# Loading a stage's weights during the stage before it, in a four-layer graph network on one core

**Profiler page.** One profiled execution on the slowest core, in us unless ns is written; L12 is line 12 of the kernel. 1 busy time (PEld: TensorE's weight loads), 2 busy tenths in 40 slices (PEclk: granted clock), 3 DMA queues, 4 the chain that ended last, 5 costly groups with the idle time before them and its releaser, 6 DMA issues. The chain is left out here.

```text
span 2631.8 us, 39619 instructions
## 1 busy us (share of the span) xinstructions
PE 1987.8 (76%) x7874; PEld 1191.0 (45%) x7875; DVE 1423.0 (54%) x3379; ACT 831.4 (32%) x2050; POOL 882.6 (34%) x989
## 2 busy tenths in 40 slices
PE   5570089596698798976579999999996697634683
PEld 2220033253354443443258888888885353322341
DVE  5764477364200466851267777777775473310554
ACT  0210034200210102641167777777774002101000
POOL 0287065174000465620043333333330000066571
PEclk9795599798799899988789999999998798855796
DMA  1110365265200475633144444444441650010462
GB/s 51 58 40 7 104 190 172 70 181 159 114 0 3 146 207 154 197 77 128 61 140 139 140 142 137 138 142 142 142 141 52 225 187 0 32 25 6 126 173 72
DMA packets 137100, 290.92 MB, mean 111 GB/s; under 512 B 43594, under 2 KB 51376, under 8 KB 136397
## 3 DMA queue, kind: packets, MB, share of 16 engines
q0 software_dynamic: 60352, 183.84, 24.9%
q1 hardware_dynamic: 73644, 102.70, 12.0%
q10 hardware_dynamic: 3040, 3.65, 0.5%
HBM read 249.82 MB, written 40.20 MB: 110 GB/s over the span
## 5 line engine op out<-in xcount | busy, mean ns | idle before, releaser
L1018 PE MATMUL psum<-gb,oh 128*128 128x512 f32 x504 | 286.3, 659 | 0.0
L713 POOL COPY idx<-srcI 128x6 int32 (+1 forms) x84 | 20.8, 248 | 756.0 <-POOLq L221 319.2
L1541 ACT ACTIVATE units<-psum,bkvc,gkvc 128x128 f32<-128x128 f32 x672 | 239.6, 445 | 0.8 <-PE psum L1495 0.8
L1428 POOL DMA_INDIRECT qg<-d_tq,idx x84 | 79.3, 945 | 347.9 <-DVE lg L1601 346.6
L720 POOL DMA_INDIRECT gb<-d_ts,idx x168 | 159.8, 951 | 66.8 <-issue 40.2
L995 DVE TENSOR_TENSOR gb<-gb,wt 128x512 f32<-128x512 f32 x252 | 172.6, 685 | 0.1
L1297 PE MATMUL psum<-msgs,marks 128*128 128x512 f32 x336 | 167.7, 623 | 5.1 <-DVE msgs L1258 4.1
L993 DVE TENSOR_SCALAR oh<-lane,dloc 128x128 f32<-128x128 f32 x252 | 74.8, 297 | 175.8 <-PE psum L1018 71.5
L1015 PEld LDWEIGHTS psum<-wt,oh 128*128 128x128 f32 x504 | 93.3, 197 | 135.2 <-issue 133.9
L1533 ACT ACTIVATE hid<-hid,nb,rs 128x512 f32<-128x512 f32 x168 | 128.0, 809 | 53.1 <-DVE nb L1580 53.1
L1214 ACT ACTIVATE msgs<-t,srt 128x128 f32<-128x128 f32 x252 | 78.2, 388 | 200.1 <-DVE t L1242 192.7
(11 more groups left out here) (323 smaller groups left out, 4372.5 us busy)
## 6 DMA issues: line engine op xcount, KB each, us to landing
d_vd<-vout SPq DMA_DIRECT2D x84, 256.0 KB, 2.5
gb<-d_vd SPq DMA_DIRECT2D x21, 1024.0 KB, 5.5
W<-in_L_gnn_W SPq DMA_DIRECT2D x2, 4096.0 KB, 19.9
spread<-d_dlocd SPq DMA_DIRECT2D x6, 896.0 KB, 4.2
h3r<-d_h3d SPq DMA_DIRECT2D x84, 64.0 KB, 3.3
Wqkv<-in_L_gnn_Wqkv SPq DMA_DIRECT2D x1, 3072.0 KB
d_h3d<-h SPq DMA_DIRECT2D x21, 128.0 KB
gb<-d_ts,idx POOLq DMA_INDIRECT x168, 4.0
```

The source lines that it names most:

```text
L1018: pe.matmul(e.acc[:, bass.ds(blk * D, D)], e.oh[:, u, :], e.gb2[:, u, :], start=False, stop=True, skip_group_check=True).then_inc(used, 1)
L1541: i = a.activation(e.units[:, (4 * k + c) * P:(4 * k + c + 1) * P], e.ps[3 + k][:, c * P:(c + 1) * P], ACT.Relu, scale=e.gkvc[:, 4 * k + c ...
```

**Old kernel.**

| What | Before |
|---|---|
| median of three executions | 2637.22 us (2636.77 to 2639.93) |
| span of the profiled execution | 2631.8 us |
| TensorE matmul busy, mean granted clock | 1987.8 us (76%), 0.867 |
| VectorE busy | 1423.0 us (54%) |
| GpSimd busy | 882.6 us (34%) |
| ScalarE busy | 831.4 us (32%) |
| DMA moved | 290.92 MB, 110 GB/s over the span |

**Reference program.**

```python
for layer in (attention_0, equivariant_1, attention_2, attention_3):
    h = relu(layernorm(x))
    x = x + layer(h)          # in layer 3 the last norm: ... * gamma + beta, then + x
# attention_0: q, k, v = layernorm(h) @ Wqkv ; softmax over the edges of a node ; sums of v ;
#   h1 = h + agg @ Wo + bo ; h1 + gelu(layernorm(h1) @ W1 + b1) @ W2 + b2
# equivariant_1: y = h through W_up ; messages weighted by mlp(edge_attr_8) ; sums ; W_out0, W_out1
# attention_2: k, v = mlp([h[src], edge_attr_128]), q = mlp(h) ; softmax ; sums ; mlp([sums, h])
# attention_3: t = h @ W.T ; logits from a_src, a_dst, et_emb[type], weight ; softmax ; sums
```

**Change tried.** Weights and inputs are loaded during the stage before the one that uses them, by `start_loads` on SyncE inside a compute block, and each group of loads has a semaphore that lives for the whole program. The users wait on that semaphore. The block of the first inputs no longer waits for them: the destinations come first and on a queue of their own, and the copies of the edge fields go from VectorE to GpSimd. `renew` clears consecutive semaphores with one instruction. Layer 2's tables are stored while the queries are computed and while the edge weights are split, and only GpSimd's gathers wait for them. Buffers that live across stages are taken from the right end of SBUF.

```diff
+def start_loads(sp, loads):
+    for sem, tile, src in loads:
+        sp.dma_start(tile, src, allow_slow_non_contiguous=True).then_inc(sem, 16)
-def node_ln(e, name, src, dst, func):
+def node_ln(e, name, src, dst, func, needs=(), loads=()):
...
+        if loads:
+            @block.sync
+            def _(sp):
+                start_loads(sp, loads)
         @block.vector
         def _(v):
+            hold(v, *needs)
             ln_vector(v, e, s, src)
...
 def prepare(e, i):
...
         @block.sync
         def _(sp):
+            sp.dma_start(e.dsts[:, :], ...).then_inc(e.dst_in, 16)
+            for tile, src in ((e.srcs, i["src"]), (e.kinds, i["edge_type_8"]), (e.weights, i["edge_weight"])):
+                sp.dma_start(tile[:, :], ...).then_inc(e.fields_in, 16)
+            for tile, src in ((e.a4, ...), (e.a8, ...), (e.a8n, ...)):
+                sp.dma_start(tile[:, :, :], ...).then_inc(e.fields_in, 16)
             sp.wait_ge(ph_ready, 1)
-            sp.dma_start(e.rec..., e.phantom...).then_inc(filled, 16)
-            sp.wait_ge(filled, 16)
+            sp.dma_start(e.rec..., e.phantom...).then_inc(e.filled, 16)
         @block.scalar
         def _(a):
             a.wait_ge(built, 4)
-            a.dma_start(e.x ...).then_inc(loaded, 16)            # two parts
-            for tile, src in (srcs, dsts, kinds, weights, a4, a8, a8n): ...then_inc(loaded, 16)
+            a.dma_start(e.x ...).then_inc(e.x_in, 16)
             for tile, src in e.loads0:
-                a.dma_start(tile, src).then_inc(loaded, 16)
-            a.wait_ge(loaded, 16 * (9 + len(e.loads0)))
+                a.dma_start(tile, src, allow_slow_non_contiguous=True).then_inc(e.extra_in, 16)
...
 def count_edges(e):
+        @block.gpsimd
+        def _(g):
+            g.wait_ge(e.dst_in, 16)
+            g.wait_ge(e.fields_in, 16 * 6)
+            ...                                  # the seven copies into e.small, before on VectorE
         @block.vector
         def _(v):
-            ...                                  # the seven copies into e.small
+            v.tensor_copy(e.lowerb[:, :], e.lower[:, :]).then_inc(e.lowb, 1)
+            v.wait_ge(e.dst_in, 16)
+            v.tensor_copy(e.dstf[:, :], e.dsts[:, :]).then_inc(floated, 1)
+            v.wait_ge(floated, 1)
...
 # l2_edges, GpSimd, ahead of its gathers
+            g.wait_ge(e.tables_stored, 16 * (1 + NB))
...
         def renew():
-                    for handle in sems.held:
-                        g.sem_clear(handle)
+                    held = sorted(handle.num for handle in sems.held)
+                    while held:
+                        n = 1
+                        while n < len(held) and held[n] == held[0] + n:
+                            n += 1
+                        g.sem_clear(range(held[0], held[0] + n))
+                        held = held[n:]
...
 # layer 0: g1c, b1lc, g2c, b2lc, Wm1, Wm2, Wm3 join e.loads0; load "w0a", "wm" and "w0b" go
+                node_ln(e, "n0", e.x, e.h, ACT.Relu, needs=[(e.x_in, 32)], loads=[Wqkv, bqkv])
-                weighted_sums(e, "b0", 8, e.tv)
+                weighted_sums(e, "b0", 8, e.tv, [Wo, bor, b1c])
                 node_linear(e, "wo", ...,
-                            before=h_and_bias)
+                            needs=[(e.Wo_in, 48)], before=h_and_bias, loads=[W1, W2, b2r])
-                ffn(e)
+                ffn(e, [Wup0, Wup1, Wm4, Wo0, Wo1])
 # layer 1: load "w1" goes
-            l1_out(e, e.h, e.t0)
+            l1_out(e, e.h, e.t0, [hkW1, hvW1, hqW1, hkb1, hvb1, hqb1, hqW2, hqb2, hkb2, hvb2, gqc, bqc,
+                                  hkW2, hvW2, hkW1e, hvW1e, gnc, bnc, gkvc, gkvc, bkvc, bkvc])
 # layer 2: load "w2a" (the eight columns waited for, then the other fourteen) goes
                 node_linear(e, "q2", ...,
+                            loads=[(stored, e.tkv.rearrange("(b p) n -> p b n", p=P), e.tkv_[:, :, :])])
                     with nc.Block() as block:
                         @block.vector
                         def _(v):
                             for b in range(NB):
                                 v.tensor_tensor(e.t0[:, b, :], e.tq2_[:, b, 0:D], e.hkb2[:, :], ALU.mult).then_inc(dots, 1)
-                            v.wait_ge(dots, NB)
                             for b in range(NB):
+                                v.wait_ge(dots, b + 1)
                                 v.tensor_reduce(e.tq2_[:, b, D:D + 16], ...).then_inc(dots, 1)
-                            v.wait_ge(dots, 2 * NB)
-                    store_table(e, "t2", [(e.tkv, e.tkv_[:, :, :]), (e.tq2, e.tq2_[:, :, :])])
+                        @block.sync
+                        def _(sp):
+                            for b in range(NB):
+                                sp.wait_ge(dots, NB + b + 1)
+                                sp.dma_start(e.tq2[b * P:(b + 1) * P, :], e.tq2_[:, b, :]).then_inc(stored, 16)
                 node_linear(e, "no1", ...,
+                            loads=[W3, asrc, adst, gamma, beta])
 # layer 3: load "w3" goes
```

More of the change, by code:

```diff
@@ L131, in _, with node_linear @@
             ln_scalar(a, e, s, src, dst, func)
-def node_linear(e, name, srcs, dstT, gb, funcT, lin, evac, ln=None, needs=(), before=None):
+def start_loads(sp, loads):
+    for sem, tile, src in loads:
+        sp.dma_start(tile, src, allow_slow_non_contiguous=True).then_inc(sem, 16)
+def node_linear(e, name, srcs, dstT, gb, funcT, lin, evac, ln=None, needs=(), before=None, loads=()):
     nc = e.nc
@@ L276, in _ @@
         def _(sp):
+            sp.dma_start(e.dsts[:, :], i["dst"].rearrange("(p c) -> p c", c=EC)).then_inc(e.dst_in, 16)
+            for tile, src in ((e.srcs, i["src"]), (e.kinds, i["edge_type_8"]), (e.weights, i["edge_weight"])):
+                sp.dma_start(tile[:, :], src.rearrange("(p c) -> p c", c=EC)).then_inc(e.fields_in, 16)
+            for tile, src in ((e.a4, i["edge_attr_4"]), (e.a8, i["edge_attr_8"]), (e.a8n, i["edge_attr_8_n2"])):
+                sp.dma_start(tile[:, :, :], src.rearrange("(p c) f -> p c f", c=EC)).then_inc(e.fields_in, 16)
             sp.wait_ge(ph_ready, 1)
-            sp.dma_start(e.rec.rearrange("(p j) f -> p (j f)", p=P), e.phantom.rearrange("p j f -> p (j f)")).then_inc(filled, 16)
-            sp.wait_ge(filled, 16)
+            sp.dma_start(e.rec.rearrange("(p j) f -> p (j f)", p=P), e.phantom.rearrange("p j f -> p (j f)")).then_inc(e.filled, 16)
         @block.scalar
@@ L283, in _ @@
             a.wait_ge(built, 4)
[L284 to L287, removed]
@@ L288, in _ @@
-            for tile, src in ((e.a4, i["edge_attr_4"]), (e.a8, i["edge_attr_8"]), (e.a8n, i["edge_attr_8_n2"])):
-                a.dma_start(tile[:, :, :], src.rearrange("(p c) f -> p c f", c=EC)).then_inc(loaded, 16)
+            a.dma_start(e.x[:, 0:NB - 1, :], i["x"][0:(NB - 1) * P, :].rearrange("(b p) n -> p b n", p=P)).then_inc(e.x_in, 16)
+            a.dma_start(e.x[0:NODES - (NB - 1) * P, NB - 1, :], i["x"][(NB - 1) * P:NODES, :]).then_inc(e.x_in, 16)
             for tile, src in e.loads0:
-                a.dma_start(tile, src).then_inc(loaded, 16)
@@ L292, in _ @@
-            a.wait_ge(loaded, 16 * (9 + len(e.loads0)))
+                a.dma_start(tile, src, allow_slow_non_contiguous=True).then_inc(e.extra_in, 16)
 def count_edges(e):
     nc = e.nc
-    fields = e.sem("fields")
+    fields, floated = e.sem("fields"), e.sem("dst_floated")
     marked, used, cleared = e.sem("cnt_marked"), e.sem("cnt_used"), e.sem("cnt_cleared")
     with nc.Block() as block:
+        @block.gpsimd
+        def _(g):
+            g.wait_ge(e.dst_in, 16)
+            g.wait_ge(e.fields_in, 16 * 6)
+            for at, n, src in ((F_SRC, 1, e.srcs), (F_DST, 1, e.dsts), (F_TYPE, 1, e.kinds), (F_W, 1, e.weights)):
+                g.tensor_copy(e.small[:, :, at:at + 1], src[:, :, None]).then_inc(fields, 1)
+            for at, n, src in ((F_A4, 4, e.a4), (F_A8, 8, e.a8), (F_A8N, 8, e.a8n)):
+                g.tensor_copy(e.small[:, :, at:at + n], src[:, :, :]).then_inc(fields, 1)
+            g.wait_ge(fields, 7)
@@ L301, in _ @@
         @block.vector
         def _(v):
[L304 to L308, removed]
@@ L960, in _ @@
                 gather_loop(g, e, name, [(e.srcI, table, e.gb0)], msg, [got.sems])
+            if prefetch:
+                @block.sync
+                def _(sp):
+                    start_loads(sp, prefetch)
         else:
@@ L967, in turn @@
                                  e.vd[bass.ds(it * (U * P), U * P), :].rearrange("(u p) n -> p u n", p=P)).then_inc(got[r], 16)
[L969 to L972, removed]
+                ring_turns(sp, turn, lambda: start_loads(sp, prefetch))
         @block.scalar
@@ L1053, in _, with ffn @@
                 st.settle()
-def ffn(e):
+def ffn(e, loads):
     nc = e.nc
@@ L1311, in _, with l1_out @@
             v.wait_ge(taken, NB)
-def l1_out(e, first, second):
+def l1_out(e, first, second, loads):
     nc = e.nc
@@ L1722, in program @@
```

(129 more changed lines are left out.)

53 lines of the change are left out of this document (24 added, 29 removed).

**Effect.** The kernel now needs 3.1% less time.

The changed kernel takes 2553.63 us (median of four executions, 2552.31 to 2560.3), against 2636.99 us for the kernel before, timed beside it. The ratio is 0.9686, 95% interval 0.9671 to 0.9701: 83.4 us less. The prediction was 2550 us.

The account below looks back on a forecast made before the run. No engine's arithmetic bounds the kernel where the change acts; all engines stand still at stage boundaries. Gains of 12 + 18 + 20 + 20 + 6 + 11.5 = 87.5 us take 2637.2 to about 2550 us, range 2530 to 2568.

Parts of the forecast that it names:

- start, to the first mark: Before the first cast VectorE idles 25.2 us for all inputs; ScalarE still issues behind x, so 12 us gain.
- layer 2's first norm: Longest norm wait, 24.0 us; its 22 loads move beside a projection but may outlast it, so 18 us gain.
- the other three layer norms: Waits of the remaining norms behind load blocks, 24.1 us; 20 us gain, since some clearing of semaphores stays.
- attention output: VectorE's wait of 20.8 us there goes nearly whole, 20 us, as its weights arrive during the weighted sums.
- first gather of layer 0: Gap of 7.3 us from the last one-hot to the first index copy; 6 us of it counted as gain.
- layer 2's table store: Stores between layer 2's last reduce and the weight split, 12.4 us, go beside the split; 11.5 us gain.
- a short clear: Clearing of semaphores at the norms' boundaries that stays, the reason for counting 20 of 24.1 us.
- The rival: Denser TensorE work lowers the mean clock from 0.867 to 0.82: matmuls +114 us, about 2664 us; slower given 0.03.

**Why the prediction was right, and where its terms were off.**

The prediction said that the kernel stood still at its stage boundaries while weights were issued and awaited, that the change takes these stalls away, and that about 87.5 us would go: 2637 to 2550 us. Measured were 83.4 us less, 2553.6 us. The main cause is as stated: no engine works less (TensorE 1987.8 and 1990.6 us, VectorE 1423.0 and 1423.8 us), and the idle time at the boundaries fell by 78 us, from 120.9 to 42.6. What is left of the span outside them hardly moved: 2510.9 us before, 2508.0 after. With the loads of four boundaries put back into blocks of their own, 42.1 us came back, 39.4 of them in those waits.

Term by term, as the trace of before and after has them:

| Idle time at | predicted gain | before | after | gain |
|---|---|---|---|---|
| start, to the first mark | 12 | 32.4 | 28.0 | 4.4 |
| layer 2's first norm | 18 | 24.04 | 9.94 | 14.1 |
| the other three layer norms | 20 | 24.07 | 2.52 | 21.5 |
| attention output | 20 | 20.79 | 0.47 | 20.3 |
| first gather of layer 0 | 6 | 7.27 | 0.87 | 6.4 |
| layer 2's table store | 11.5 | 12.40 | 0.83 | 11.6 |
| sum | 87.5 | | | 78.3 |

The first instructions of the other three norms (layers 0, 1 and 3) in the timeline, first of the kernel before, then of the changed one; the number in brackets is VectorE's idle time before them:

```profile
92.35 3.06 DVE L92 BATCH_NORM_STATS2 stats<-x 128x6 f32<-128x512 f32 x5 [4.62 <-PEq L1669]
...
857.84 3.07 DVE L92 BATCH_NORM_STATS2 stats<-x 128x6 f32<-128x512 f32 x5 [9.33 <-PEq L1669]
...
2264.90 3.07 DVE L92 BATCH_NORM_STATS2 stats<-x 128x6 f32<-128x512 f32 x5 [10.12 <-PEq L1669]
```

```profile
83.93 3.07 DVE L92 BATCH_NORM_STATS2 stats<-x 128x6 f32<-128x512 f32 x5 [0.47 <-PEq L362]
...
812.19 3.06 DVE L92 BATCH_NORM_STATS2 stats<-x 128x6 f32<-128x512 f32 x5 [0.90 <-PEq L1783]
...
2187.32 3.07 DVE L92 BATCH_NORM_STATS2 stats<-x 128x6 f32<-128x512 f32 x5 [1.15 <-PEq L1783]
```

SyncE's last issue around the attention output, before the change (VectorE goes on at 668.05 us) and after it (VectorE had gone on at 632.54 us):

```profile
654.36 13.21 SPq L1675 DMA_DIRECT2D b2r<-in_L_gnn_b  x1
```

```profile
633.38 14.94 SPq L143 DMA_DIRECT2D b2r<-in_L_gnn_b  x1
```

- **The start was sized too high**, at 12 us for 4.4. The prediction saw that ScalarE still issues behind the large x load, but took the issuing as shorter than it became: the change puts seven small loads there in place of seven edge fields, and the queue was busy until 26.7 us, where the old wait had ended at 29.8. So the wait itself fell by only 2.4 us (25.2 to 22.8); the other 2.0 us are the copies that went from VectorE to GpSimd. The destinations did not hold it: with the small loads issued in the next block the first mark came at 6.0 us and the kernel took 2531.9 us, 21.7 us less.
- **Layer 2's loads**: the prediction said that 22 issues of some 19 us might outlast a projection of 20 us and took 6 us off. They took 26.9 us (1112.5 to 1139.4), so 9.9 us stayed. With ten of them issued later the wait was 0.95 us and the kernel took 2545.0 us. This term was right in kind and 4 us too high.
- **Attention output, first gather, table store**: within 0.4 us each. For the attention output the prediction's reason, that its weights now arrive during the weighted sums, was only half of it. Its own loads were issued by 649.0 us; then SyncE issued two matrices and a bias for the stage behind it until 667.57 us, and VectorE went on 0.48 us later. These three now lie beside the attention output's own projection (632.4 to 648.3 us, the projection runs until 655.1), which the prediction did not count on. Here, as at layer 2's norm (issuing until 1198.44 us, VectorE on at 1198.93), every engine stood still for most of the wait until loads had been issued, most of which nobody needed yet. The store put back alone reopened its gap of 12.4 us, in a kernel of 2570.1 us; the 16.5 us between the medians include some 5 us that lie in earlier stages and are scatter.
- **What the prediction did not divide**: it named the loads for the norms' waits and left "a short clear". A third of what was gained there had been the clearing (12.1 of 35.6 us). One instruction per run of semaphores, put alone into the kernel before, took 16.1 us off (9.5 to 18.5), 15.1 of them at the norms and the first gather. So of the 83.4 us about 40 are the loads of four boundaries (39.4 by the waits, 42.1 by the medians), 15 the clears, 12 the table store and 4 the start. The first norm's loads and the first gather's share without its clears, 4.2 and about 3.5 us by the trace, were not tried alone.
- **The rival** was that denser work lowers TensorE's granted clock. No trace here shows that: the mean rose from 0.867 to 0.878, and the matmuls' busy time stayed. The projection of the attention output even ran 1.2 us shorter (23.8 to 22.6 us): before, TensorE had been without a matmul for 25.85 us and its granted clock then stood at 0.50, the lower level of 1.2 GHz, until about 674 us, for 6 us; after, it had been without one for 5.46 us and stood there for 4 us (632.5 to 636.5 us).
- **The total came closer than its terms, which is in part luck.** The named terms were 9.2 us too high together (87.5 for 78.3), and 5.1 us of the measured gain lie in none of them. Of these, 2.9 are differences of the stages outside the boundaries: layer 3 from its norm to the end went from 366.9 to 363.3 us, and the other stages changed by at most 1.7 us either way. In the traces of these two kernels and six variants of them layer 3 takes 359.4 to 366.9 us, so no cause can be read from this. The other 2.2 us are the difference between the medians (83.4) and the two profiled executions (81.2).

The Trainium skill, "DMA: Bandwidth & Descriptors", section "Rules for kernel authors", advises issuing a transfer early, computing, and waiting on its semaphore late. The trace agrees, with 20.3 us at the attention output. On the same page of the Trainium skill, section "Issuing engines are not separate DMA queues", it is said that issuing from several engines saves only the sequencer's issuing time, usually small beside the transfer. Here that time was not small: taking it out of the block that it held gave back 21.7 us at the start and 8.7 us at layer 2.

**What to carry to other kernels.**

A load that is issued inside a compute block is free only if the issuing ends before the compute: when planning, add up the issue times as they are behind large loads of the same queue, not those of a load alone, and put small loads that nobody needs soon into the next long block. At each stage boundary, split the idle time by its rows into clearing, issuing and waiting before pricing a change; a chain that names only "the block's end" hides which of them it is. Work that is really on the path, such as a stall in which every engine is idle, can be summed one for one.

**What the runs showed of the hardware that was not expected.**

- **The time to issue a DMA depends on what stands ahead in its queue.** The same column of 512 floats took 0.50 us to issue on SyncE's queue before the change, where one other column was the only issue in over 50 us, and 6.91 us on ScalarE's queue behind x and the other small loads after it:

```profile
88.57 0.50 SPq L1673 DMA_DIRECT2D b1lc<-in_L_gnn_ln_b  x1
```

```profile
12.10 1.30 ACTq L308 DMA_DIRECT2D g1c<-in_L_gnn_ln_g  x1
13.43 6.91 ACTq L308 DMA_DIRECT2D b1lc<-in_L_gnn_ln_b  x1
20.36 2.10 ACTq L308 DMA_DIRECT2D g2c<-in_L_gnn_ln_g  x1
```

  Likewise layer 2's columns of 2 KB took up to 2.5 us each behind the weights, and 0.38 to 0.51 us when they were issued after a pause of six us in the issuing. Large loads ahead are enough for it: after the change `b2r` (256 KB) took 14.94 us to issue behind two matrices of 4096 KB each, with no column among them and nothing issued on that queue in the 100 us before. Columns alone do not do it: before the change eight of them, issued first and one behind another from 1179.00 us on, took 0.38 to 0.51 us each. How much the columns add at the start was not tried apart.
- **Another queue is not held up by it.** The destinations, issued on SyncE's queue at 0.82 us, were in use at 5.65 us, while ScalarE's queue was still held behind x, in the kernel whose small loads come later. That load was issued before x (1.84 us), but in the changed kernel SyncE's issues from 2.84 to 5.54 us took 0.34 to 0.92 us each, while ScalarE's single issue behind x took from 2.96 to 12.07 us.
- **Clearing semaphores one by one has a price.** The kernel before with clears in runs shows 252 instructions fewer, 12 of them missing matmul records, and 15.1 us less at the boundaries: some 0.06 us for each of about 240 clears.
- **Scatter of stages whose code is the same.** In the traces of the two kernels and their six variants layer 0's gathers, from the first index copy to the attention output's wait, took 316.7 to 323.8 us, and the four executions of the changed kernel alone lie between 2552.31 and 2560.3 us. So a difference of a few us is read from the boundary's own rows rather than from the medians.
